# Order of the output projection and the projection units in an attention block, with the PSUM banks and the orders of ACT and DVE that go with it

**Profile.** How to read it: one execution, slowest core, us unless ns; L and a number is a source line. 1 busy time by engine, 2 the same in 40 slices (tenths; PEclk the granted TensorE clock), 3 DMA queues, 4 the chain that set the end, 5 groups by cost and what they waited for, 6 DMA issues and landing times.

```text
span 1520.5 us, 20495 instructions
## 1 busy us (share of the span) xinstructions
PE 1381.6 (91%) x6784; PEld 1105.1 (73%) x6784; DVE 1125.1 (74%) x2030; ACT 882.1 (58%) x2328; POOL 662.3 (44%) x524
## 2 busy tenths in 40 slices
PE   6996599999999999999999999999999999998998
PEld 5884477777777777777777777777777777776887
DVE  6776577777777777777777777777777777777564
ACT  5663465665565556555665566556655665666441
POOL 0002555455555555545555545455555555561000
PEclk9998899999999999999999999999999999999999
DMA  6000222212221222121221222122122221220011
GB/s 214 29 0 21 76 63 63 70 35 63 70 63 35 63 70 70 35 63 45 68 56 49 63 70 56 49 63 67 52 49 63 70 56 49 56 56 8 15 47 51
DMA packets 49577, 85.99 MB, mean 57 GB/s; under 512 B 7616, under 2 KB 8512, under 8 KB 49472
## 3 DMA queue, kind: packets, MB, share of 16 engines
q1 hardware_dynamic: 49472, 84.68, 20.6%
HBM read 38.52 MB, written 4.19 MB: 28 GB/s over the span
## 4 chain that ended last, share of the span: by engine, by line
PE 51%; DVE 27%; ACT 15%; issue 5%; POOL 1%; DMA 1%; DVEq 0%; SPq 0%; POOLq 0%; ACTq 0%
PE ps L435 10%; PE ps L352 8%; PE ps L354 8%; PE ps L353 8%; PE ps L437 8%; ACT probs L630 7%; DVE qT L864 6%; DVE kT L864 5%; DVE nmax L891 4%; DVE ps L888 4%; PE ps L474 4%; DVE oT_lo L750 3%; ACT qT L623 2%; ACT oT_hi L547 2%; PE ps L467 2%
## 5 line engine op out<-in xcount | busy, mean ns | idle before, releaser
L435 PE MATMUL ps<-xT_hi,codes 128*128 128x512 f32 x768 | 328.8, 428 | 87.7 <-ACT qT L623 86.3
L864 DVE SCALAR_TENSOR_TENSOR qT<-ps,qks,qT 128x512 f32<-128x512 f32 x384 | 287.9, 750 | 105.0 <-ACT qT L623 77.5
L995 POOL TENSOR_TENSOR qT<-qT,cosq 128x512 f32<-128x512 f32 x128 | 165.3, 1292 | 354.7 <-DMA swap<-qT 354.7
L437 PE MATMUL ps<-xT_lo,codes 128*128 128x512 f32 x768 | 302.4, 394 | 0.0
L435 PEld LDWEIGHTS ps<-xT_hi,codes 128*128 128x128 f32 x768 | 144.8, 189 | 177.0 <-ACT qT L623 130.6
L630 ACT ACTIVATE probs<-ps,nmax 128x128 f32<-128x128 f32 (+1 forms) x512 | 209.8, 425 | 78.1 <-DVE nmax L891 78.1
L352 PE MATMUL ps<-w_hi,oT_hi 128*128 128x512 f32 (+1 forms) x544 | 232.0, 426 | 0.9 <-DVE oT_lo L750 0.9
L354 PE MATMUL ps<-w_lo,oT_hi 128*128 128x512 f32 (+1 forms) x544 | 216.2, 397 | 0.0
L547 ACT ACTIVATE oT_hi<-ps 128x512 fp32r<-128x512 f32 (+1 forms) x144 | 86.1, 598 | 223.8 <-PE ps L354 184.3
L353 PE MATMUL ps<-w_hi,oT_lo 128*128 128x512 f32 (+1 forms) x544 | 215.7, 397 | 0.0
L640 ACT ACTIVATE probs<-probs,rinv 128x128 f32<-128x128 f32 (+1 forms) x512 | 194.1, 454 | 19.5 <-DVE rinv L895 19.5
(11 more groups left out here) (95 smaller groups left out, 2424.4 us busy)
## 6 DMA issues: line engine op xcount, KB each, us to landing
swap<-qT SPq DMA_DIRECT2D x256, 128.0 KB, 2.3
raw<-qkv_codes SPq DMA_DIRECT2D x48, 256.0 KB, 2.9
raw<-o_codes SPq DMA_DIRECT2D x32, 256.0 KB, 2.9
scl<-o_scales SPq DMA_DIRECT2D x32, 256.0 KB, 3.4
swap<-kT SPq DMA_DIRECT2D x64, 128.0 KB, 2.3
out<-x SPq DMA_DIRECT2D x8, 512.0 KB, 2.8
x<-x_in SPq DMA_DIRECT2D x1, 2560.0 KB, 13.2
qT<-f_weights SPq DMA_DIRECT2D x8, 256.0 KB, 6.0
```

The lines of the kernel that those rows point to most:

```text
L435: pe.matmul(bank_of(f), codes[:, u, c, :], xT_hi[:, duo, c, :], start=True, stop=False, skip_group_check=True)
L437: pe.matmul(bank_of(f), codes[:, u, c, :], xT_lo[:, duo, c, :], start=False, stop=True, skip_group_check=True).then_inc(p_done, 1)
L864: dve.scalar_tensor_tensor(out=to, in0=bank_of(FILL[n, c]), scalar=scale_of(n, c), in1=to, op0=ALU.mult, op1=ALU.add).then_inc(ev_done, 1)
L995: pool.tensor_tensor(q, q, cos[:, :].unsqueeze(1).to_broadcast([P, 2, S]), ALU.mult).then_inc(cosm_done, 1)
```

**Old kernel.**

| what | value |
|---|---|
| median of 3 runs | 1524.44 us (1516.91 to 1525.95) |
| the profiled execution, its own time | 1522.28 us |
| its span | 1520.5 us |
| mean granted TensorE clock | 0.985 |
| PE busy | 1381.6 us (91%) |
| DVE busy | 1125.1 us (74%) |
| ACT busy | 882.1 us (58%) |
| POOL busy | 662.3 us (44%) |
| PE L435 idle before, released by ACT L623 | 86.3 us |
| POOL L995 idle before, released by the DMA of the swap (queries) | 354.7 us |

**Computes.**

```python
def _dequant(codes, scales):                      # scales: one per 128 input rows
    return (codes.astype(jnp.float32) - 8.0) * jnp.repeat(scales, GS, axis=0)
...
q = hidden_states @ _dequant(q_codes, q_scales)
k = hidden_states @ _dequant(k_codes, k_scales)
v = hidden_states @ _dequant(v_codes, v_scales)
...
q = _rope(q)
k = _rope(k)
...
scores = jnp.einsum('bhqd,bhkd->bhqk', q, k) * scale + mask[None, None]
attn = jax.nn.softmax(scores, axis=-1)
out = jnp.einsum('bhqk,bhkd->bhqd', attn, v)
out = out.transpose(0, 2, 1, 3).reshape(b, s, NH * HD)
return out @ _dequant(o_codes, o_scales)
```

**Change tried.** TensorE does both halves of the output projection in a row, ahead of the first unit. The round of three banks has no place for the transposed values any more: these go to the first bank of the scores, once the exponentials of the first half are done. The last chunk of the first unit goes to the first output bank, the first chunk of the second unit to the second output bank. The values of an item wait until those chunks have been read. ACT no longer splits exponentials and normalisation around the first chunks, normalises the first half before the exponentials of the second, and makes the output weights ready between the two high parts of the output. DVE does the mask apart from the row maximum, accumulates both output halves and dequantises ahead of the first unit's chunks, and reads the third unit's chunks before the low part of the first output half.

```diff
+def bank_plan():
+    plan, before, last, ring = {}, {}, {}, 0
+    order = [(n, c, None) for n in FIRST_UNITS for c in range(DC)]
     for i in range(ITEMS):
         for k, n in enumerate(units_of(i)):
             if n is not None:
-                order += [(n, c) for c in range(DC)]
-            if k == 0 and i % 2 == 0:
-                order.append((None, i // 2))
-    return order
+                order += [(n, c, {(0, DC - 1): 0, (1, 0): 1}.get((k, c))) for c in range(DC)]
+    for n, c, y in order:
+        if y is None:
+            plan[n, c] = ("p", ring % 3)
+            before[n, c] = last.get(ring % 3)
+            last[ring % 3] = (n, c)
+            ring += 1
+        else:
+            plan[n, c] = ("y", y)
+    return plan, before
...
+        vt_ps = ps[:, 2048:2560]
...
+        def bank_of(n, c):
+            kind, k = BANK[n, c]
+            return p_ps[k] if kind == "p" else y_ps[k]
+
+        def read_out(eng, n, c):
+            if c == 0:
                 eng.wait_ge(ev0_done, n + 1)
             else:
                 eng.wait_ge(ev_done, 3 * n + c)
...
@@ TensorE @@
-            def unit(n):
+            def unit(n, i=0):
...
                 for c in range(DC):
-                    f = FILL[n, c]
-                    bank_free(pe, f)
+                    kind, k = BANK[n, c]
+                    if kind == "y":
+                        if i:
+                            pe.wait_ge(acc_done[k], i)
+                    elif BEFORE[n, c] is not None:
+                        read_out(pe, *BEFORE[n, c])
...
             def value_transposes(j):
-                f = FILL[None, j]
                 pe.wait_ge(ev_done, 3 * (UNITS * j + V) + 3)
-                bank_free(pe, f)
+                pe.wait_ge(exp_done[0], 2 * j + 1)
                 for k in range(2 * HALVES):
-                    mm = pe.transpose(bank_of(f)[:, k * P:(k + 1) * P], vT[:, k * P:(k + 1) * P], ident[:, :])
+                    mm = pe.transpose(vt_ps[:, k * P:(k + 1) * P], vT[:, k * P:(k + 1) * P], ident[:, :])
...
             def p_transposes(i):
                 pe.wait_ge(norm_done[0], i + 1)
+                if i % 2 == 0:
+                    pe.wait_ge(vl_done, i // 2 + 1)
...
             def values(i, t):
...
+                n = units_of(i)[t]
+                if n is not None:
+                    read_out(pe, n, 0 if t else DC - 1)
...
             def item(i):
                 a, b, c = units_of(i)
                 if i:
                     out_project(i - 1, 0)
+                    out_project(i - 1, 1)
                 if a is not None:
-                    unit(a)
+                    unit(a, i)
                 if i % 2 == 0:
                     value_transposes(i // 2)
-                if i:
-                    out_project(i - 1, 1)
                 if b is not None:
-                    unit(b)
+                    unit(b, i)
                 p_transposes(i)
                 if c is not None:
-                    unit(c)
+                    unit(c, i)
...
@@ ScalarE @@
             def item(i):
...
-                exps(i, 0, range(REP))
-                exps(i, 1, range(0, 2))
+                exps(i, 0)
+                normalise(i, 0)
+                exps(i, 1)
                 if a is not None:
                     first_chunk(a)
-                exps(i, 1, range(2, REP))
+                normalise(i, 1)
                 if i % 2 == 0:
                     j = i // 2
                     act.wait_ge(vt_done, j + 1)
-                    split_hi(v_hi[:, :, :].rearrange("p t d -> p (t d)"), bank_of(FILL[None, j]), vh_done)
-                normalise(i, 0, range(REP))
-                normalise(i, 1, range(0, 2))
+                    split_hi(v_hi[:, :, :].rearrange("p t d -> p (t d)"), vt_ps, vh_done)
                 if b is not None:
                     first_chunk(b)
-                normalise(i, 1, range(2, REP))
...
-                for t in range(HALVES):
-                    act.wait_ge(o_done[t], i + 1)
-                    split_hi(oT_hi[:, t, :], y_ps[t], oh_done[t])
-                for kind, g, k in ready_in(i):
-                    ready(kind, g, k)
+                out_hi(i, 0)
+                for piece in ready_in(i):
+                    if piece[0] == "o":
+                        ready(*piece)
+                out_hi(i, 1)
+                for piece in ready_in(i):
+                    if piece[0] != "o":
+                        ready(*piece)
...
@@ VectorE @@
             def item(i):
...
+                add_mask(i, 1)
+                inverse(i, 0)
                 row_max(i, 1)
-                inverse(i, 0)
                 if i:
                     accumulate(i - 1, 0)
+                for kind, g, k in ready_in(i):
+                    dequant(kind, g, k)
+                inverse(i, 1)
+                if i:
+                    accumulate(i - 1, 1)
                 if a is not None:
                     chunks(a)
-                inverse(i, 1)
                 if i % 2 == 0:
-                    j = i // 2
-                    dve.wait_ge(vh_done, j + 1)
-                    split_lo(v_lo[:, :, :].rearrange("p t d -> p (t d)"), bank_of(FILL[None, j]),
+                    dve.wait_ge(vh_done, i // 2 + 1)
+                    split_lo(v_lo[:, :, :].rearrange("p t d -> p (t d)"), vt_ps,
                              v_hi[:, :, :].rearrange("p t d -> p (t d)"), vl_done)
-                if i:
-                    accumulate(i - 1, 1)
...
                     chunks(b)
                 for k in range(3):
                     p_lo(i, k)
-                out_lo(i, 0)
                 if c is not None:
                     chunks(c)
+                out_lo(i, 0)
                 if not last:
+                    add_mask(i + 1, 0)
                     row_max(i + 1, 0)
                 out_lo(i, 1)
-                for kind, g, k in ready_in(i):
-                    dequant(kind, g, k)
```

More of the change, by code:

```diff
@@ L62 @@
 FIRST_UNITS = list(range(UNITS + 1))
-def fill_order():
-    order = [(n, c) for n in FIRST_UNITS for c in range(DC)]
+def bank_plan():
+    plan, before, last, ring = {}, {}, {}, 0
+    order = [(n, c, None) for n in FIRST_UNITS for c in range(DC)]
     for i in range(ITEMS):
@@ L71, in fill_order @@
             if n is not None:
-                order += [(n, c) for c in range(DC)]
-            if k == 0 and i % 2 == 0:
-                order.append((None, i // 2))
-    return order
-FILLS = fill_order()
-FILL = {x: k for k, x in enumerate(FILLS)}
+                order += [(n, c, {(0, DC - 1): 0, (1, 0): 1}.get((k, c))) for c in range(DC)]
[8 more added lines that the diff above has]
+    return plan, before
+BANK, BEFORE = bank_plan()
 READY = {1: [("o", 0)], 2: [("o", 1)], 3: [("o", 2)], 4: [("q", 1), ("q", 0), ("q", 2)],
@@ L432, in unit @@
                 for c in range(DC):
-                    f = FILL[n, c]
-                    bank_free(pe, f)
-                    pe.matmul(bank_of(f), codes[:, u, c, :], xT_hi[:, duo, c, :], start=True, stop=False,
+                    kind, k = BANK[n, c]
[4 more added lines that the diff above has]
+                        read_out(pe, *BEFORE[n, c])
+                    to = bank_of(n, c)
+                    pe.matmul(to, codes[:, u, c, :], xT_hi[:, duo, c, :], start=True, stop=False,
                               skip_group_check=True)
-                    pe.matmul(bank_of(f), codes[:, u, c, :], xT_lo[:, duo, c, :], start=False, stop=True,
+                    pe.matmul(to, codes[:, u, c, :], xT_lo[:, duo, c, :], start=False, stop=True,
                               skip_group_check=True).then_inc(p_done, 1)
             def value_transposes(j):
-                f = FILL[None, j]
                 pe.wait_ge(ev_done, 3 * (UNITS * j + V) + 3)
-                bank_free(pe, f)
+                pe.wait_ge(exp_done[0], 2 * j + 1)
                 for k in range(2 * HALVES):
-                    mm = pe.transpose(bank_of(f)[:, k * P:(k + 1) * P], vT[:, k * P:(k + 1) * P], ident[:, :])
+                    mm = pe.transpose(vt_ps[:, k * P:(k + 1) * P], vT[:, k * P:(k + 1) * P], ident[:, :])
                 mm.then_inc(vt_done, 1)
@@ L620, in first_chunk, with exps @@
             def first_chunk(n):
-                f = FILL[n, 0]
                 act.wait_ge(p_done, DC * n + 1)
-                act.activation(features(n), bank_of(f), ACT.Copy, scale=scale_of(n, 0)).then_inc(ev0_done, 1)
-            def exps(i, t, heads):
+                act.activation(features(n), bank_of(n, 0), ACT.Copy, scale=scale_of(n, 0)).then_inc(ev0_done, 1)
+            def exps(i, t):
                 act.wait_ge(nmax_done[t], i + 1)
                 w = P * (t + 1)
-                for h in heads:
+                for h in range(REP):
                     at = W * t + h * w
@@ L631, in exps, with normalise @@
                                         bias=nmax[:, t, h:h + 1], accum_out=rsum[:, t, h:h + 1])
-                if heads[-1] == REP - 1:
```

(24 more changed lines are left out.)

**Predicted.** TensorE was taken to bound the attention stage, with stalls it does not choose. Even items at 18.7 us plus odd at 20.4 made 39.1 us against 39.2, 3 us over 31.5 pairs, counted as lost: 1524 us, range 1492 to 1550.

**After the run.** Slower: a run takes 1.4% more time than it did.

| | before | after |
|---|---|---|
| median | 1522.9 us (1516.91 to 1525.95, 4 runs) | 1545.4 us (1540.84 to 1549.03, 4 runs) |
| ratio, 95% interval | | 1.014 (1.0114 to 1.0165) |
| profiled execution, its own time and span | 1522.28, 1520.5 us | 1545.44, 1543.7 us |
| mean granted TensorE clock | 0.985 | 0.967 |

A forecast was written before the change was run, and what follows sets the result against it.

The forecast's parts named there:

- The chain of the rope: Odd items: late first unit, chunks, swap and GpSimd start the scores at 16.5 us, not 15.7; item 19.6 to about 20.4 us.
- The even item: Even items, no rope at their end: some 1.6 us less idle, 0.8 us given back; 19.5 to about 18.7 us.
- 0.8 us given back to the transposed values and to chunk-by-chunk waits: Even items: value transposes hold up the probabilities' transposes, and the last unit waits for VectorE by chunk; 0.8 us lost.
- the sum: Odd plus even item: 18.7 + 20.4 = 39.1 us against 39.2, 3 us over 31.5 pairs.
- the wait before the units turns into a longer one before the scores: TensorE's 1.77 us idle ahead of an odd item's unit goes; an idle piece of about 2.6 us precedes each second scores.
- the way to the slower side: About 2.6 us idle before each second scores lowers the granted clock behind it: 0.8 us more per odd item, 1549 us.

**Why the prediction was wrong, though its range held the time.**

Forecast were 1524 us (1492 to 1550) and most likely no change beyond 1%, with a chance of 0.25 for slower by more; measured were 1545.4 us against 1522.9 us, slower by 1.4%.

- **The main cause.** In odd items the unit projected first is the last query that the next scores need. Behind both halves of the output projection it starts 5.6 us into the item instead of 2.9 us. Its rope (swap by DMA, three GpSimd operations) then ends 16.45 us into the item; TensorE idles 2.6 us in front of the scores; and in 19 of 30 odd items the matmuls behind that wait run at 1.2 GHz, which makes most of these items 21.97 us and not 20.4. With the order of before put back in odd items alone the changed kernel took 1485.3 us, 60 us less. With the wait filled by ten matmuls that compute nothing, and the rope as late as before, it took 1514.3 us: about 31 of the 60 us are the lower clock, the rest is the late rope.
- **The chain of the rope was right.** Forecast: scores 16.5 us into the odd item, the item 20.4 us long. Measured: 16.45 us, and 20.4 us wherever the clock did not fall. The pieces held as well: start of the unit to VectorE's first chunk 1.45 us, the chunks 2.46 us, from there to GpSimd's start behind the swap 2.9 us, GpSimd 4.0 us.
- **The even item was mis-sized, on the cautious side.** The prediction took it from 19.5 to 18.7 us, with 0.8 us given back to the transposed values and to chunk-by-chunk waits. It came to a median of 18.12 us (before: 19.26). The wait of the probabilities' transposes for the low part of the values is 0.4 us in each such item, and in the item that the trace shows at 688.19 to 706.31 us the last unit has no wait between its chunks.
- **The step that failed is the sum's silence on the clock.** The prediction said that the wait before the units turns into a longer one before the scores and that the two items cancel. In idle time they nearly do: 87.7 to 8.1 us before the units, 8.2 to 87.5 us before the scores. But it kept the lower clock out of its sum, at nothing, and named it only as the way to the slower side, at 0.8 us an odd item for which it had no row. It measured 1.6 us in an item where the clock fell (21.97 against 20.4), 1.0 us in the mean odd item (21.61 against 20.59 with the wait filled), 31 us between the two kernels. The kernel before paid far less for the same idle time: it lay in pieces of 1.1 to 1.8 us ahead of the units (46 of over 1 us), and 5 items had a slow stretch.
- **Luck in the slower case.** The 1549 us that the prediction gave for its way to the slower side lie near the 1545.4 us measured because two misses cancel in part: it had the even item at 18.7 us where the mean is 18.01, and the odd one at 21.2 us where the mean is 21.61.
- **The books.** Taken from the traces item by item, odd items cost +69.8 us and even items -45.6 us, together +24.2 us, against 22.5 us between the medians. Of the +69.8 us some 38 are the late rope (31 x (20.59 - 19.36), the item with the wait filled against the item before) and the other 32 the clock. An estimate from the granted clock alone agrees: (1 - 0.967) x 1543.7 - (1 - 0.985) x 1520.5 = 28 us lost to the lower clock, so that without it the change would have been a few us to the good; with the wait filled the changed kernel is 0.6% faster than the one before.
- **What else it could have been.** The bank plan and the new orders of ACT and DVE are not the cause: most of them remain where odd items alone have the old order, and that kernel is 2.4% faster than the one before; all of them remain where the scores are made to read the third query in place of the fourth, and wait for one rope less, and that kernel took 1424.6 us. Nor does density lower the clock: in that kernel TensorE was 98% busy at a granted clock of 1.00.

The Trainium skill, page "TensorE: Matmul & The Clock Gate", section "Wait — 56ns, not 53.3ns?", gives 426.7 ns from start to start for 512 columns at the lower clock and 215.7 ns at the higher one. The slow stretches here agree with 0.43 us; the full ones are a little above it, 0.23 us. Its section "HAM oscillation — how this bites in real kernels" describes a matmul loop in which a wait before each burst makes each burst start slow. That is the shape found here, with a rope in place of a load, and with two differences: the page draws waits of about 3 to 5 us, where here most were 2.6 us, and it has every burst start slow, where here 19 of 30 did.

Not settled: why the other 11 of the 30 odd items escaped. Their waits were 2.3 to 2.65 us long, as in most of the items where the clock fell, so the length of the wait alone does not decide it. No run was made on it.

**What to carry to other kernels.**

When work is moved ahead of a unit, ask which unit of the period feeds the longest chain through other engines, and keep that one early: here the even items wanted the new order and the odd ones the old, and the mixture took 1485.3 us where either order throughout took 1522.9 and 1545.4. Two idle pieces that add up to one are not the same as that one: price a merged wait with the granted clock behind it. Where such a wait can't be removed, matmuls that compute nothing, put into it, tell at once how much of its cost is the clock.

**What was unexpected of the hardware.**

Waits of about 2.6 us in front of the scores were followed by 1.2 GHz in 19 of 30 items, waits of about 1.9 us in 3 of 30 (the kernel with the old order in odd items), waits of 1.1 to 1.8 us ahead of the units in 5 of 46 (the kernel before), and filled waits with some 0.35 us of idle left in none of 30. Item 61 is left out in this count: TensorE waits elsewhere in it, and the clock fell behind 2.5 to 3.4 us of idle in each of the three changed kernels named here. Ten matmuls that compute nothing made a TensorE-bound kernel 31 us faster.
